# Attention features in row tiles, heads in column tiles, one reciprocal for a whole row block

## The chip, the cores and the metric

The kernel runs on all 8 cores of one Trainium2 chip. Each core computes one of the 8 batch entries (1024 tokens of 128 channels) alone, and no core talks to another. The metric is device microseconds of the slowest core.

A core has a matrix engine (PE, with its weight loads listed apart as PEld), a vector engine (DVE), an activation engine (ACT), a general engine (POOL), and a queue that issues transfers (SP). Each works through its own list of instructions in order and waits on semaphores. Matrix results go to eight banks of 128 x 512 numbers, from which DVE and ACT read. All data here is 32-bit; an ordinary fp32 matrix product is listed as two instructions, so "x8" in a row on PE is four products.

## The reference, cut to what matters

Four layers follow one another, each normalised going in and coming out: random-feature linear attention (A), a gated feed-forward with a shift (B), a linear recurrence (C), a mixture of experts (R for its router, X for its experts). The change lies in A:

```
q, k, v = split(layernorm(x) @ w_qkv.T)          # 16 heads of 8 channels
q, k = rope(q), rope(k)
phi(t) = exp(t @ sorf_features - sum(t * t) / 2) / sqrt(32)     # 32 features a head
S     = einsum('chlm,chld->chmd', phi(k), v);  sum_k = sum(phi(k), over tokens)
numer = einsum('chlm,chmd->chld', phi(q), S)
denom = maximum(einsum('chlm,chm->chl', phi(q), sum_k), 1e-6)
x = x + layernorm((numer / denom[..., None]) @ w_out.T)
```

## The kernel before, in words

Every engine's list is written out by hand in `build`, call by call; a call is one step on one engine for one block, and its name ends in the engine. A table `BANK` says which bank a step's result takes, and `take` makes a step wait until the bank's last reader is done.

Layer A works on two blocks of four token tiles (index a), from the head sums on in four blocks of two tiles (index c). For each block PE projects queries, keys and, with pairs of channels swapped, both again (L443, L450); DVE multiplies by cosine and sine and adds (`a_cos_dve`, `a_sin_dve`, `a_rope_dve` L490) and ACT squares (`a_squares_act` L466). The rotated channels and the squares go into one tile `lsq`, laid out so that one product over 128 rows gives the features of eight heads: half of the rows are rotated channels, the other half squares.

`a_keys_pe` (L506) makes the features of one key tile, two products of 256 columns in one bank, and `a_keys_act` (L512) takes their exponential. `a_state_pe` (L525, L529) sums features against values and against ones, four groups of 32 output rows each, into one bank over all eight tiles. DVE masks the sum, PE transposes it, DVE copies it (L536, L546, L552). `a_queries_pe` (L563) makes features of queries, 512 columns a product, `a_queries_act` (L568) their exponential. `a_heads_pe` (L585) multiplies, with 128 tokens as rows of the result, eight products of 36 columns for a c: 32 numerators and 4 denominators. `a_divide_dve` clips the 32 denominators of a token (L594), takes reciprocals (L596) and multiplies (L599); PE transposes the quotient (L608), ACT copies it (L613), `a_out_pe` (L621) projects it.

Layers B, C and R follow for each c: statistics on DVE (L281, L285), the root on POOL (L299, L301), the normalisation on DVE (L307), a transposition on PE (L324), a copy on ACT, then products, then `ln_add` on DVE (L316). The recurrence runs over the four c in order (`c_scan_dve` L753, L758). X begins when the router's input of c = 0 is there: `x_hidden_pe` (L925 to L928) and `x_down_pe` (L964) go through 14 pieces of the hidden width for three blocks of tiles (two, four and two tiles), with ACT (L934), DVE (L942) and POOL (L951) between them. The hidden results share three banks.

On POOL, the steps `split_lo_pool` (L411) make the low parts of the expert weights out of the high parts that ACT makes (`split_hi_act` L405).

Of the kernel before, what the change touches and what calls it, by code (L numbers as in the profile page):

```python
# [14 lines left out]
P = 128  # L15
B, L, D = 8, 1024, 128
NT = L // P
TA = 4
# [12 lines left out]
ND = GR + GH  # L31
# [45 lines left out]
    ("lin", 0, 0): 5, ("lin", 0, 1): 4, ("swap", 0, 0): 0, ("swap", 0, 1): 0, ("t", 0): 2, ("v", 0): 6,  # L77
    ("lin", 1, 0): 1, ("lin", 1, 1): 4, ("swap", 1, 0): 7, ("swap", 1, 1): 3, ("t", 1): 7, ("v", 1): 7,
}
BANK = {  # L80
    ("st", 0): 6, ("sorf", 0): 6, ("sorf", 1): 1,
# [3 lines left out]
    ("num", 0): 2, ("num", 1): 6, ("num", 2): 7, ("num", 3): 1,  # L85
# [20 lines left out]
def build(nc, x, consts, wqkv, halves, rope, mats, wg, wu, wd, out):  # L106
    ctx = ExitStack()
    with ctx:
# [52 lines left out]
        sbd = sb("sbd", [P, NG, ND])  # L161
        den = sb("den", [P, TC * NG, GH])
        otk = sb("otk", [P, TC, D])
# [66 lines left out]
        a_np, a_max, a_den, a_o = sem("a_np"), sem("a_max"), sem("a_den"), sem("a_o")  # L230
        a_ot, a_otc, a_y = sem("a_ot"), sem("a_otc"), sem("a_y")
# [253 lines left out]
        def a_rope_dve(dve, a, w):  # L485
            dve.wait_ge(a_cos[w], a + 1)
            dve.wait_ge(a_sin[w], a + 1)
            for k in range(2):
                r = slice(k * HP, (k + 1) * HP)
                ins = dve.tensor_tensor(block_a(lsq[r, w, k, :], a), rot[r, w, :], swp[r, w, :], ALU.add)  # L490
            ins.then_inc(a_rope[w], 1)
# [5 lines left out]
        def a_keys_pe(pe, i):  # L497

            a = i // TA
            after(pe, s_sorf_v, 4)  # L500
            after(pe, a_rope[KEYS], a + 1)
            after(pe, a_sq[KEYS], a + 1)
            k0 = BANK["kf", i]
            take(pe, k0, a_ke, i + 1)
            for k in range(2):
# [4 lines left out]
        def a_keys_act(act, i):  # L510
            act.wait_ge(a_kf, i + 1)
            act.activation(kphi[:, i, :, :].rearrange("p g f -> p (g f)"), banks[BANK["kf", i]][:, :],  # L512
                           ACT.Exp).then_inc(a_ke, 1)

        def a_state_pe(pe, i):
# [3 lines left out]
            after(pe, a_ke, i + 1)  # L519
# [21 lines left out]
        def a_state_transpose_pe(pe):  # L541
            k = BANK["st", 0]
            after(pe, a_sm, 1)
            take(pe, k, a_state, 2)
# [4 lines left out]
        def a_state_dve(dve):  # L549
            z = banks[BANK["st", 0]]  # L550
            dve.wait_ge(a_st, 1)
            dve.tensor_copy(sbd[:, :, 0:GR], z[:, 0:P].rearrange("p (g v) -> p g v", g=NG)).then_inc(a_state, 1)  # L552
            dve.tensor_copy(sbd[:, :, GR:ND], z[:, P:2 * P].rearrange("p (g h r) -> p g h r", g=NG, h=GH)[:, :, :, 0]  # L553
                            ).then_inc(a_state, 1)

        def a_queries_pe(pe, a, g):
# [4 lines left out]
            k, f = divmod(g, NG // 2)  # L561
            take(pe, BANK["qf", a, g], a_qe, NG * a + g + 1)
            pe.matmul(banks[BANK["qf", a, g]][:, :], feat[:, k, f * P:(f + 1) * P], block_a(lsq[:, QUERIES, k, :], a),  # L563
                      start=True, stop=True).then_inc(a_qf, 1)
# [11 lines left out]
        def a_heads_pe(pe, c, q):  # L576

            k, i = BANK["num", c], c * TC + q
            after(pe, a_state, 2)
            after(pe, a_qe, NG * (i // TA + 1))  # L580
            if q == 0:
                take(pe, k, a_o, c + 1)
            for g in range(NG):
                z = (q * NG + g) * ND
                ins = pe.matmul(banks[k][:, z:z + ND], tile(qphi[:, g, :], i), sbd[:, g, :], start=True, stop=True)  # L585
            if q == TC - 1:
                ins.then_inc(a_np, 1)
# [1144 lines left out]
```

## Time and profile before

| | us |
|---|---|
| median of 3 runs | 149.74 |
| lowest, highest of them | 149.28, 167.77 |
| profiled execution | 148.98 |
| its span on the slowest core | 147.2 |
| spans of the eight cores | 145.4 to 147.2 |
| busy PE, PEld, DVE, ACT, POOL | 135.2, 104.7, 89.0, 63.8, 82.4 |

The profiled execution's own time is 1.8 us above the span of its slowest core. Busy time of PE counts each product's way through the array too, so that products that follow each other closely overlap in it: rates on PE are read from the distance between starts, not from the durations. The highest of the three runs stands apart from the other two.

### The profile page before, as it was taken

To read this page: it belongs to the slowest core of one execution; us is meant where nothing else is said; L and a number is where in the kernel's file an instruction comes from. 1 tells how busy PE (TensorE), PEld (TensorE's weight loads), DVE (VectorE), ACT (ScalarE), POOL (GpSimd) and SP (SyncE) were. 2 spreads that over 40 slices of the span, in tenths; PEclk is the share of its full clock that TensorE was granted. 3 is DMA by queue.
4 is the path that set the end of the run, shared out by engine and by line. 5 is a ranking of instruction groups with operands and counts; after the bars stand their busy time and mean duration, and the time that the engine had idled before them with its cause. 6 is when DMAs were issued, how large, how long until landed. Compare 5 with 4: busy or idle time off the path is not lost.

```text
span 147.2 us, 2498 instructions; the slowest of 8 cores (145.4 to 147.2 us)
## 1 busy us (share of the span) xinstructions
PE 135.2 (92%) x834; PEld 104.7 (71%) x834; DVE 89.0 (60%) x326; ACT 63.8 (43%) x177; POOL 82.4 (56%) x120
## 2 busy tenths in 40 slices
PE   6669999999989997989999999999999999999950
PEld 2235575896847985769899988877578677599930
DVE  0675896002982799987999972995156644433701
ACT  4013577784137345647554363434432431374220
POOL 0651000059825457674958998714749975279711
PEclk9955999999999999999999999999999999999996
DMA  5899960000000000000000000000000000000211
GB/s 81 220 340 288 322 241 2 4 0 4 0 0 2 0 4 2 0 0 0 2 4 0 0 0 4 0 2 0 0 0 0 0 4 0 0 2 0 71 36 36
DMA packets 2716, 6.16 MB, mean 42 GB/s; under 512 B 272, under 2 KB 1296, under 8 KB 2704
## 3 DMA queue, kind: packets, MB, share of 16 engines
q1 hardware_dynamic: 2704, 6.01, 13.6%
q8 instruction: 6, 0.10, 0.3%
q14 instruction: 6, 0.05, 0.1%
HBM read 5.49 MB, written 0.52 MB: 41 GB/s over the span
## 4 chain that ended last, share of the span: by engine, by line
PE 76%; DVE 8%; ACT 5%; POOL 3%; issue 2%; DMA 2%; POOLq 1%; DVEq 0%; ACTq 0%
PE bank L964 16%; PE bank L925 9%; PE bank L928 9%; PE bank L926 9%; PE bank L506 5%; PE bank L563 4%; PE bank L450 3%; PE bank L443 2%; DMA xres<-x 2%; PE bank L585 2%; PE bank L324 2%; PE bank L458 2%; PE bank L978 1%; PE bank L743 1%; DVE xres L316 1%
## 5 line engine op out<-in xcount | busy, mean ns | idle before, releaser
L942 DVE TENSOR_TENSOR kphi<-bank,wg_st 128x256 f32<-128x256 f32 (+3 forms) x42 | 21.3, 509 | 24.0 <-PE bank L928 17.8
L951 POOL TENSOR_TENSOR kphi<-kphi,wu_st 128x256 f32<-128x256 f32 (+1 forms) x33 | 29.6, 925 | 8.4 <-ACT wu_st L891 7.6
L934 ACT ACTIVATE wg_st<-bank 128x256 f32<-128x256 f32 (+3 forms) x42 | 18.9, 456 | 26.3 <-PE bank L928 23.3
L964 PE MATMUL bank<-kphi,wd_sb 128*128 128x256 f32 (+3 forms) x84 | 28.9, 451 | 0.0
L925 PE MATMUL bank<-xh,wg_lo 128*128 128x256 f32 (+3 forms) x42 | 17.4, 414 | 0.1
L925 PE MATMUL bank<-xh,wu_lo 128*128 128x256 f32 (+3 forms) x42 | 17.0, 405 | 0.0
L964 PEld LDWEIGHTS bank<-kphi,wd_sb 128*128 128x128 f32 (+1 forms) x84 | 14.4, 189 | 2.8 <-issue 1.4
L411 POOL TENSOR_TENSOR wu_lo<-wu_st,wu_hi 128x440 fp32r<-128x440 f32 x4 | 4.5, 1126 | 19.6 <-ACT wu_hi L405 19.6
L928 PE MATMUL bank<-xl,wg_hi 128*128 128x256 f32 (+3 forms) x42 | 13.5, 321 | 0.0
L928 PE MATMUL bank<-xl,wu_hi 128*128 128x256 f32 (+3 forms) x42 | 13.4, 319 | 0.0
L926 PE MATMUL bank<-xh,wu_hi 128*128 128x256 f32 (+3 forms) x42 | 13.4, 318 | 0.0
L926 PE MATMUL bank<-xh,wg_hi 128*128 128x256 f32 (+3 forms) x42 | 13.3, 318 | 0.0
L845 POOL TENSOR_TENSOR ew<-euler,ew 128x16 f32<-128x16 f32 x4 | 11.6, 2902 | 2.3 <-DVE ew L838 2.3
L925 PEld LDWEIGHTS bank<-xh,wg_lo 128*128 128x128 f32 (+1 forms) x42 | 7.8, 187 | 2.4 <-DVE kphi L942 1.1
L926 PEld LDWEIGHTS bank<-xh,wg_hi 128*128 128x128 f32 (+1 forms) x42 | 7.9, 188 | 1.4 <-issue 1.0
L585 PEld LDWEIGHTS bank<-sbd,qphi 128*128 128x128 f32 x64 | 7.8, 192 | 1.4 <-DVE sbd L553 0.5
L925 PEld LDWEIGHTS bank<-xh,wu_lo 128*128 128x128 f32 (+1 forms) x42 | 7.8, 187 | 1.4 <-ACT wg_st L934 0.5
L292 ACT ACTIVATE yb<-bank 128x128 f32<-128x128 f32 x24 | 6.4, 277 | 5.6 <-PE bank L776 2.5
L926 PEld LDWEIGHTS bank<-xh,wu_hi 128*128 128x128 f32 (+1 forms) x42 | 7.9, 187 | 1.3 <-issue 0.7
L928 PEld LDWEIGHTS bank<-xl,wg_hi 128*128 128x128 f32 (+1 forms) x42 | 7.8, 186 | 0.7
L928 PEld LDWEIGHTS bank<-xl,wu_hi 128*128 128x128 f32 (+1 forms) x42 | 7.8, 186 | 0.7
L563 PE MATMUL bank<-lsq,feat 128*128 128x512 f32 x16 | 7.7, 605 | 0.6 <-DVE lsq L490 0.6
(167 smaller groups left out, 294.3 us busy)
## 6 DMA issues: line engine op xcount, KB each, us to landing
cos_sin<-rope SPq DMA_DIRECT2D x2, 512.0 KB, 7.2
wd_sb<-wd SPq DMA_DIRECT2D x1, 896.0 KB, 15.0
wg_st<-wg SPq DMA_DIRECT2D x1, 880.0 KB, 10.8
wu_st<-wu SPq DMA_DIRECT2D x1, 880.0 KB, 13.3
xres<-x SPq DMA_DIRECT2D x4, 128.0 KB, 4.7
out<-xres SPq DMA_DIRECT2D x4, 128.0 KB, 1.8
wqkv_sb<-wqkv SPq DMA_DIRECT2D x1, 320.0 KB, 5.6
mats_sb<-mats SPq DMA_DIRECT2D x1, 320.0 KB, 8.7
```

The costliest lines, as they stand in the source:

```text
L292: ins = act.activation(yb[:, i, :], y(i), ACT.Square, scale=D ** -0.5, accum_out=ln.mv[:, i, 1:2])
L506: ins = pe.matmul(banks[k0][:, k * HM:(k + 1) * HM], tile(lsq[:, KEYS, k, :], i), feat[:, k, :], start=True, stop=True)
L563: pe.matmul(banks[BANK["qf", a, g]][:, :], feat[:, k, f * P:(f + 1) * P], block_a(lsq[:, QUERIES, k, :], a), start=True, stop=True).then_i ...
L585: ins = pe.matmul(banks[k][:, z:z + ND], tile(qphi[:, g, :], i), sbd[:, g, :], start=True, stop=True)
L845: pool.tensor_tensor(ew[:, s, :], euler[:, :].rearrange("p (t e) -> p t e", t=TC), ew[:, s, :], ALU.pow).then_inc(r_exp, 1)
L925: pe.matmul(y, lo[:, c], xh[:, x_cols(b)], start=True, stop=False)
L926: pe.matmul(y, hi[:, c], xh[:, x_cols(b)], start=False, stop=False)
L928: pe.matmul(y, hi[:, c], xl[:, x_cols(b)], start=False, stop=True).then_inc(x_u if up else x_g, 1)
L934: act.activation(sil[0:m, n % SIL_RING, 0:x_wide(b)], banks[hidden_bank(b, k, 0)][0:m, 0:x_wide(b)], ACT.Silu).then_inc(x_sil, 1)
L942: dve.tensor_tensor(gc[0:m, n % GU_RING, 0:x_wide(b)], banks[hidden_bank(b, k, 1)][0:m, 0:x_wide(b)], sil[0:m, n % SIL_RING, 0:x_wide(b)], ...
L951: pool.tensor_tensor(z, z, cw[:, x_cols(b)], ALU.mult).then_inc(x_gc, 1)
L964: pe.matmul(banks[Y_BANK][:, 0:x_wide(b)], wd_sb[0:m, j, :], gc[0:m, n % GU_RING, 0:x_wide(b)], start=(k == 0), stop=(k == NJ - 1)).then_i ...
```

## The change

Five things change.

- The tile `lsq` is laid out anew: all 128 rotated channels in one part, all 128 squares in the other, so that squares and sums are one instruction of 128 partitions each instead of two of 64.
- Features of keys and queries are made in four row tiles: a product reads 32 rows (four heads) and gives 128 columns of weights, four such products write four different banks, and the part of the squares is added to the part of the rotated channels in a second pass. `a_keys_pe` is now called once per block of four tiles and fills four banks, one for each group of heads.
- The head sums turn round: features are now what streams, the state is the weight, in four column tiles of 32 (`a_heads_pe`), and numerators (bank "num") and denominators (bank "dn") come as channels by tokens, each denominator repeated for its head's eight channels.
- `a_divide_dve` takes the reciprocal of 128 x 256 denominators straight from the bank, then clips and multiplies in one instruction, and writes what L613 wrote. The transposition L608 and the copy L613 are gone.
- The lists of all engines and the table of banks are written anew throughout.

```
         def a_squares_act(act, a, w):
 
             act.wait_ge(a_swap[w], a + 1)
-            z = banks[BANK_A["swap", a, w]]
-            for k in range(2):
-                ins = act.activation(block_a(lsq[(1 - k) * HP:(2 - k) * HP, w, k, :], a), z[k * HP:(k + 1) * HP, :], ACT.Square)
-            ins.then_inc(a_sq[w], 1)
+            act.activation(block_a(lsq[:, w, 1, :], a), banks[BANK_A["swap", a, w]][:, :], ACT.Square).then_inc(a_sq[w], 1)
...
-        def a_keys_pe(pe, i):
-
-            a = i // TA
+        def a_keys_pe(pe, a):
+
             after(pe, s_sorf_v, 4)
             after(pe, a_rope[KEYS], a + 1)
             after(pe, a_sq[KEYS], a + 1)
-            k0 = BANK["kf", i]
-            take(pe, k0, a_ke, i + 1)
-            for k in range(2):
-                ins = pe.matmul(banks[k0][:, k * HM:(k + 1) * HM], tile(lsq[:, KEYS, k, :], i),
-                                feat[:, k, :], start=True, stop=True)
-            ins.then_inc(a_kf, 1)
...
+            for g in range(NG):
+                take(pe, BANK["kf", a, g], a_ke, NG * a + g + 1)
+            for q, i in enumerate(tiles_a(a)):
+                for part in range(2):
+                    for g in range(NG):
+                        r, k, f = slice(g * GR, (g + 1) * GR), g // 2, g % 2
+                        ins = pe.matmul(tile(banks[BANK["kf", a, g]], q), tile(lsq[r, KEYS, part, :], i),
+                                        feat[r, k if part == 0 else 1 - k, f * P:(f + 1) * P],
+                                        start=(part == 0), stop=(part == 1))
+                        if part == 1 and q == TA - 1:
+                            ins.then_inc(a_kf, 1)
...
+        def a_queries_pe(pe, a):
...
+            for part in range(2):
+                for g in range(NG):
+                    r, k, f = slice(g * GR, (g + 1) * GR), g // 2, g % 2
+                    ins = pe.matmul(banks[BANK["qf", a, g]][:, :], feat[r, k if part == 0 else 1 - k, f * P:(f + 1) * P],
+                                    block_a(lsq[r, QUERIES, part, :], a), start=(part == 0), stop=(part == 1))
+                    if part == 1:
+                        ins.then_inc(a_qf, 1)
...
+        def a_heads_pe(pe, c):
+
+            after(pe, a_state, 1)
+            after(pe, a_qe, NG * (c * TC // TA + 1))
+            for part, name, done in ((1, "dn", a_dp), (0, "num", a_np)):
+                take(pe, BANK[name, c], a_o, c + 1)
+                for g in range(NG):
+                    r = slice(g * GR, (g + 1) * GR)
+                    ins = pe.matmul(banks[BANK[name, c]][r, 0:WC], sbd[:, part, r], block_c(qphi[:, g, :], c),
+                                    start=True, stop=True)
+                ins.then_inc(done, 1)
 
         def a_divide_dve(dve, c):
...
+            dve.wait_ge(a_dp, c + 1)
+            after(dve, a_o, c)
+            dve.reciprocal(den[:, :], banks[BANK["dn", c]][:, 0:WC]).then_inc(a_den, 1)
             dve.wait_ge(a_np, c + 1)
...
+            dve.scalar_tensor_tensor(out=block_c(ot, c), in0=den[:, :], scalar=1.0 / DEN_EPS,
+                                     in1=banks[BANK["num", c]][:, 0:WC], op0=ALU.min, op1=ALU.mult).then_inc(a_o, 1)
```

Line numbers of the changed kernel differ from those before. On PE, from the first key features to the first sums of the state, the list was (L506 key features, L458 values, L563 query features, L525 and L529 the state):

```order
L506 MATMUL bank<-feat,lsq 128x256 x2
L458 MATMUL bank<-wqkv_sb,xta 128x128 x4
L506 MATMUL bank<-feat,lsq 128x256 x4
L563 MATMUL bank<-lsq,feat 128x512 x3
L506 MATMUL bank<-feat,lsq 128x256 x10
L525 MATMUL bank<-kphi,vals 32x128 x4
L529 MATMUL bank<-kphi,ones 32x128 x4
```

Now, in the same place (L500 key features, L456 values, L521 and L525 the state):

```order
L500 MATMUL bank<-feat,lsq 128x128 x32
L456 MATMUL bank<-wqkv_sb,xta 128x128 x4
L500 MATMUL bank<-feat,lsq 128x128 x32
L521 MATMUL bank<-kphi,vals 32x128 x4
L525 MATMUL bank<-kphi,ones 32x128 x4
```

The 16 products of 256 columns are 64 products of 128 columns over 32 rows each, and the query features of the first block moved behind the first four tiles of the state.

On DVE, from the first quotient (`a_divide_dve` for c = 0) to the first statistics for layer B, the list was:

```order
L594 TENSOR_SCALAR den<-bank 128x32
L596 RECIPROCAL den<-den 128x32
L599 TENSOR_TENSOR otk<-bank,den 128x256
L474 TENSOR_TENSOR rot<-bank,cos_sin 128x512
L490 TENSOR_TENSOR lsq<-rot,swp 64x512 x2
L594 TENSOR_SCALAR den<-bank 128x32
L596 RECIPROCAL den<-den 128x32
L599 TENSOR_TENSOR otk<-bank,den 128x256
L316 SCALAR_TENSOR_TENSOR xres<-bank,out_a_r,xres 128x128 x2
L281 BN_STATS in_b_st<-xres 128x6 x2
```

Now the piece from the first reciprocal to the first normalisation for layer B reads:

```order
L591 RECIPROCAL den<-bank 128x256
L594 SCALAR_TENSOR_TENSOR xta<-den,bank 128x256
L483 TENSOR_TENSOR lsq<-rot,swp 128x512
L591 RECIPROCAL den<-bank 128x256
L594 SCALAR_TENSOR_TENSOR xta<-den,bank 128x256
L314 SCALAR_TENSOR_TENSOR xres<-bank,out_a_r,xres 128x128 x2
L279 BN_STATS in_b_st<-xres 128x6 x2
L283 BN_AGGR in_b_mv<-in_b_st 128x2 x2
L393 TENSOR_SCALAR blh_sb<-cst 32x1
L394 TENSOR_SCALAR skip_sb<-cst 128x128
L305 TENSOR_SCALAR xn<-xres,in_b_mv,in_b_r 128x128 x2
```

The quotient takes two instructions in place of three, its reciprocal runs over 256 numbers of a partition in place of 32, and the last cosine product moved ahead of the first quotient.

## Rows read from the trace of the kernel before

**Rows 1.** The page, parts 1, 2 and 4: busy time, granted clock, chain shares.
```profile
PE 135.2 (92%) x834; PEld 104.7 (71%) x834; DVE 89.0 (60%) x326; ACT 63.8 (43%) x177; POOL 82.4 (56%) x120
...
PEclk9955999999999999999999999999999999999996
...
PE 76%; DVE 8%; ACT 5%; POOL 3%; issue 2%; DMA 2%; POOLq 1%; DVEq 0%; ACTq 0%
```

**Rows 2.** Stretches: length, then busy us (instructions) of PE, PEld, DVE, ACT, POOL; clock.
```profile
8.00:16.00 8.00, 7.38 (x23) 4.41 (x24) 5.71 (x22) 2.13 (x4) 1.85 (x4) 0.57 1.02 306
...
41.00:46.00 5.00, 4.40 (x15) 2.25 (x15) 3.19 (x12) 2.86 (x11) 1.87 (x4) 1.00 0.00 2
...
75.00:85.00 10.00, 10.00 (x74) 9.40 (x72) 9.67 (x36) 4.20 (x15) 7.84 (x15) 1.00 0.00 0
...
100.00:120.00 20.00, 20.00 (x89) 14.51 (x88) 10.04 (x20) 7.38 (x18) 14.69 (x13) 1.00 0.00 0
```

**Rows 3.** Chain of waits from 23 to 70 us: start, us, what (instructions).
```profile
25.64 4.32 PE bank L506 x20
...
43.95 1.97 ACT qphi L568 x4
...
49.94 0.82 PE bank L585 x8
```

**Rows 4.** Timeline of PE up to 30 us: start, us, what.
```profile
9.92 2.05 PE L450 MATMUL bank<-xta,wqkv_sb 128*128 128x512 f32 x2 [0.16 <-ACT xta L436]
...
19.42 1.03 PE L506 MATMUL bank<-feat,lsq 128*128 128x256 f32 x4
```

**Rows 5.** Timeline of PE from 30 to 58 us.
```profile
29.88 0.43 PE L525 MATMUL bank<-kphi,vals 128*32 128x128 f32 x8
...
32.97 0.40 PE L525 MATMUL bank<-kphi,vals 128*32 128x128 f32 x8
33.18 0.40 PE L529 MATMUL bank<-kphi,ones 128*32 128x128 f32 x8
33.52 1.13 PE L563 MATMUL bank<-lsq,feat 128*128 128x512 f32 x2
...
35.56 1.87 PE L585 MATMUL bank<-sbd,qphi 128*128 128x36 f32 x16
...
46.88 0.41 PE L324 MATMUL bank<-cst,xn 128*128 128x128 f32 x2
```

**Rows 6.** Groups on ACT by line and shape: busy us, mean ns, idle before.
```profile
L512 ACT ACTIVATE kphi<-bank 128x512 f32<-128x512 f32 x8 | 4.6, 610 | 1.8 <-PE bank L506 1.8
```

**Rows 7.** Timeline of ACT up to 70 us: the last exponential of keys.
```profile
31.74 0.65 ACT L512 ACTIVATE kphi<-bank 128x512 f32<-128x512 f32 x1
```

**Rows 8.** Groups on DVE by line and shape: busy us, mean ns, idle before.
```profile
L490 DVE TENSOR_TENSOR lsq<-rot,swp 64x512 f32<-64x512 f32 x8 | 6.1, 766 | 0.3
L482 DVE TENSOR_TENSOR swp<-bank,cos_sin 128x512 f32<-128x512 f32 x4 | 2.8, 689 | 2.1 <-ACT lsq L466 2.1
...
L599 DVE TENSOR_TENSOR otk<-bank,den 128x256 f32<-128x256 f32 x4 | 1.7, 424 | 0.1
...
L596 DVE RECIPROCAL den<-den 128x32 f32<-128x32 f32 x4 | 1.4, 353 | 0.1
...
L594 DVE TENSOR_SCALAR den<-bank 128x32 f32<-128x32 f32 x4 | 0.7, 180 | 0.0
...
L858 DVE RECIPROCAL low<-low 128x2 f32<-128x2 f32 x4 | 0.6, 158 | 0.0
```

**Rows 9.** Timeline of DVE up to 68 us: marks of the path to the experts.
```profile
53.77 0.61 DVE L316 SCALAR_TENSOR_TENSOR xres<-yb,out_b_r,xres 128x128 f32<-128x128 f32 x2 [0.16 <-POOL out_b_r L301]
...
59.65 0.68 DVE L758 TENSOR_TENSOR_SCAN hs<-swp,bank 32x256 f32<-32x256 f32 x1
...
66.01 0.60 DVE L307 TENSOR_SCALAR xn<-xres,in_r_mv,in_r_r 128x128 f32<-128x128 f32 x2
```

**Rows 10.** Timeline of PE from 58 to 72 us: the first expert product.
```profile
67.74 0.36 PE L925 MATMUL bank<-xh,wg_lo 128*128 128x256 f32 x1
```

More of the change, by code:

```diff
@@ L502, in a_keys_pe, with a_keys_act @@
             after(pe, a_sq[KEYS], a + 1)
-            k0 = BANK["kf", i]
-            take(pe, k0, a_ke, i + 1)
-            for k in range(2):
-                ins = pe.matmul(banks[k0][:, k * HM:(k + 1) * HM], tile(lsq[:, KEYS, k, :], i),
-                                feat[:, k, :], start=True, stop=True)
-            ins.then_inc(a_kf, 1)
[L510 to L513, printed above, removed]
+            for g in range(NG):
[9 more added lines that the diff above has]
+                            ins.then_inc(a_kf, 1)
+        def a_keys_act(act, a, g):
+            act.wait_ge(a_kf, NG * a + g + 1)
+            act.activation(kphi[:, a * TA:(a + 1) * TA, g, :],
+                           banks[BANK["kf", a, g]][:, :].rearrange("p (t f) -> p t f", t=TA), ACT.Exp).then_inc(a_ke, 1)
         def a_state_pe(pe, i):
@@ L518, in a_state_pe @@
             after(pe, a_v, i // TA + 1)
-            after(pe, a_ke, i + 1)
+            after(pe, a_ke, NG * (i // TA + 1))
             if i == 0:
@@ L543, in a_state_transpose_pe @@
             after(pe, a_sm, 1)
-            take(pe, k, a_state, 2)
+            take(pe, k, a_state, 1)
             for q in range(2):
@@ L560, in a_queries_pe @@
             after(pe, a_sq[QUERIES], a + 1)
[L561 to L564, printed above, removed]
+            for g in range(NG):
+                take(pe, BANK["qf", a, g], a_qe, NG * a + g + 1)
+            for part in range(2):
[5 more added lines that the diff above has]
+                        ins.then_inc(a_qf, 1)
         def a_queries_act(act, a, g):
@@ L572, in silu_table_act @@
             act.activation(warm[:, 1:2], mhalf[:, 0:1], ACT.Silu)
[L576 to L587, printed above, removed]
+        def a_heads_pe(pe, c):
[3 more added lines that the diff above has]
+                take(pe, BANK[name, c], a_o, c + 1)
+                for g in range(NG):
+                    r = slice(g * GR, (g + 1) * GR)
+                    ins = pe.matmul(banks[BANK[name, c]][r, 0:WC], sbd[:, part, r], block_c(qphi[:, g, :], c),
+                                    start=True, stop=True)
+                ins.then_inc(done, 1)
@@ L596, in a_divide_dve @@
-            dve.reciprocal(den[:, :, :], den[:, :, :]).then_inc(a_den, 1)
             dve.wait_ge(a_den, c + 1)
-            after(dve, a_ot, c)
-            dve.tensor_tensor(flat(otk[:, :, :]).rearrange("p (g h d) -> p g h d", g=TC * NG, h=GH),
-                              nd[:, :, 0:GR].rearrange("p g (h d) -> p g h d", h=GH),
-                              den[:, :, :].unsqueeze(3).broadcast_to([P, TC * NG, GH, DH]), ALU.mult).then_inc(a_o, 1)
-        def a_heads_transpose_pe(pe, c):
-            k = BANK["ot", c]
-            after(pe, a_o, c + 1)
-            take(pe, k, a_otc, c + 1)
-            for q in range(TC):
-                ins = pe.transpose(tile(banks[k], q), otk[:, q, :], ident)
-            ins.then_inc(a_ot, 1)
@@ L617, in a_out_pe @@
             after(pe, s_proj, 3)
-            after(pe, a_otc, c + 1)
+            after(pe, a_o, c + 1)
             take(pe, k, out_a.done, c + 1)
@@ L1161, in _ @@
             a_state_pe(pe, 3)
+            a_queries_pe(pe, 0)
             a_state_pe(pe, 4)
@@ L1596, in _ @@
-            r_scores_dve(dve, 1)
-            r_lo_dve(dve, 2)
-            x_product_dve(dve, 0, 13)
+            x_product_dve(dve, 0, 0)
+            c_in_dve(dve, 2)
+            x_product_dve(dve, 0, 1)
+            r_scores_dve(dve, 0)
+            x_product_dve(dve, 0, 2)
+            c_scan_dve(dve, 1)
+            x_product_dve(dve, 0, 3)
+            c_scan_dve(dve, 2)
+            x_product_dve(dve, 0, 4)
+            r_top_dve(dve, 0)
+            x_product_dve(dve, 0, 5)
+            x_product_dve(dve, 0, 6)
@@ new lines, in _ @@
+            c_add_dve(dve, 1)
+            r_stats_dve(dve, 1)
+            x_product_dve(dve, 0, 7)
+            c_add_dve(dve, 2)
+            x_product_dve(dve, 0, 8)
+            r_stats_dve(dve, 2)
+            x_product_dve(dve, 0, 9)
+            r_in_dve(dve, 1)
+            x_product_dve(dve, 0, 10)
+            r_in_dve(dve, 2)
+            x_product_dve(dve, 0, 11)
+            b_product_dve(dve, 3)
+            r_lo_dve(dve, 1)
+            b_ystats_dve(dve, 3)
+            r_lo_dve(dve, 2)
```

453 lines of the change are left out of this document (196 added, 257 removed), and 32 rows, old and new, of the table BANK.

## The prediction

> **What bounds the kernel now.** I read the page first: PE is busy 92% of the span and has 76% of the chain that ended last [rows 1]. Then the stretches: between 100 and 120 us PE is busy all 20 us, between 75 and 85 us PE all 10 and DVE 9.67 [rows 2]. So from the first expert product at 67.74 us [rows 10] to the end PE works without a rest. This change takes no work from that part, so the part only moves: what counts is how much earlier the first expert product starts. Before it the timelines show two pieces. Up to 33.6 us PE works through projections, features and state, one behind the other: the key features follow each other until the state starts at 29.88, and the head sums start at 35.56 [rows 5]. From there to 67.74 a chain of small steps (quotient, normalisations, layers B and C of block c = 0) goes from engine to engine, and the order of the lists decides.
>
> **The change, part by part.** I follow the chain of the new lists by hand, with durations of rows.
>
> *Start.* The same nine jobs on PE stand before the first key features, now from 9.92 to 19.42 [rows 4]; only one small one moved ahead of them. The first projection took 2.05 us in the stretch with a granted clock of 0.57 [rows 2, 4]; another job falls into it now. I take 18.9 for the start; 18.4 and 19.4 are the ends.
>
> *Key features.* Now 20 instructions, five tiles, take 4.32 us: 0.86 a tile, 3.46 a block of four [rows 3]. After, a block is 8 rounds (four tiles, two parts) of four products of 128 columns, in four row tiles. The trace has no row tiles. The nearest rows are the state's column tiles: four products of 128 columns side by side. Its last tile starts 3.09 us after the first, seven tiles later: 0.44 us a tile of two such rounds, 0.22 a round [rows 5]. By that a block costs 8 x 0.22 = 1.75. The other end: all weight loads in line. The head sums stream only 36 columns but load 128 columns of weights: eight instructions in 0.82 us, 0.1025 each [rows 3]. A block's 64 instructions would take 6.6. I take 1.75, as the state's rows are four independent tiles of the same width. Both blocks: 3.4 us less on PE.
>
> *Query features.* Four products of 512 columns a block become two rounds of four; by the state's rate, four times as wide, 2 x 0.87 = 1.75 in place of 3.5. Weight loads in line would be 16 x 0.1025 = 1.64, so they hide either way.
>
> *Squares and sums.* The two halves of 766 ns (L490) become one instruction of 128 partitions, for which L482 (689) is the row [rows 8]; the two halves of a square become one of the length of L512, 610 [rows 6]. That takes one half from DVE and one from ACT, four times each. By DVE's new list the sums of key block 1 end at 21.4 us.
>
> *Exponentials.* Keys of block 0 run from 18.9 to 20.65, values to 21.5, keys of block 1 to 23.3. Then ACT paces: up to the last exponential of keys it has 13 instructions of its new list (eight exponentials, one copy, four of the high parts), each 0.49 us behind the other (the four of L568) [rows 3], so 20.7 + 13 x 0.49 = 27.1, in place of 31.74 + 0.65 = 32.4 [rows 7]. Four tiles of state follow, 1.75: 28.85 in place of 33.58 [rows 5]. ACT needs 8 more (four exponentials of queries, one square, three high parts): 31.0. The head sums start at about 31.1 in place of 35.56: **4.4 us earlier**.
>
> A rule stands against this. The Trainium skill, TensorEngine Tiling (Array Packing), Key Properties, says that a change of tiling mode drains the engine. Here the mode changes some 15 times, and twice now. The rows disagree: the last products of the state start at 33.18, and the first full-width product behind them starts at 33.52 [rows 5], no later than the next round would have. I price a change at nothing.
>
> *Head sums.* Sixteen products of 36 columns for two c took 16 x 0.1025 = 1.64 us a c; now two rounds of four 256-column products, by the state's rate 0.88. The transposition and ACT's copy go.
>
> *Quotient.* Clip, reciprocal and product now take 180 + 353 + 424 ns [rows 8]. The product's successor costs the same 424. The reciprocal now runs over 256 numbers. From 2 to 32 numbers it grew from 158 to 353 ns [rows 8], 6.5 ns a number; along that line 256 cost 1.8 us. Lower end: 0.42, as any other instruction over 256 (L599) [rows 8]; upper end: eight times 353, 2.8. I take 1.8, since the line passes through both rows. A quotient then costs 2.2 us of DVE in place of 0.96, four times, all ahead of the path's own steps in DVE's list.
>
> The skill's page VectorE: DVE Perf Modes, in the part on what is physically there per lane, says that the reciprocal is an iterative divide with a repeat count of 8. At 0.96 GHz that would be an estimate of 2.1 us for 256, and four quotients would take 1.3 us more than in my sum; the rows give a smaller slope.
>
> *From head sums to the experts.* DVE: reciprocal 0 from 31.9 (behind sine and cosine of queries 1), product to 34.15, sums of queries to 34.85, second quotient to 37.1. PE: query features of block 1 from 34.9 to 36.65; ACT: three exponentials, the squares of output 1, the fourth exponential, to 39.4; PE: head sums of c = 2, to 40.3. Then b_transpose for c = 0 starts at 40.4 in place of 46.88 [rows 5]: 6.5 us earlier. DVE's third and fourth quotients stand between that and the sum of layer B, which ends at 48.5 in place of 54.38 [rows 9]: 5.9. The scan of c = 0 now stands behind the statistics of c = 3 and the sum of c = 1 (1.5 us): it starts at 55.2 in place of 59.65: 4.4. The router's normalisation ends at 61.9 in place of 66.6, the first expert product starts at 63.0 in place of 67.74 [rows 9, 10]: **4.7 us earlier**. So what the quotients cost is what the gone transpositions and the freer list gave.
>
> *Experts.* One value step of layer B, two products of 128 columns, moved behind the start; at 0.22 each, as long as a round of the state, PE has 0.45 more to do there. DVE has the same steps to do, in another order, and at 75 to 85 us no rest to spare [rows 2]; I cost that at nothing, and at 1.5 us for the range. POOL's four low parts that moved late end before 63.
>
> **Sum.** 4.7 - 0.45 = 4.25 us. A hand chain leaves out hops between engines; "issue" has 2% of the chain [rows 1], 0.65 of 32 us. That leaves 3.6: 148.98 - 3.6 = 145.4 against the profiled execution. That one is 0.3 below the lowest and 0.76 below the median of the runs shown, so I write 145.7.
>
> **Rivals.**
> *A, row tiles don't overlap.* If weight loads of different row groups go in line, keys cost 13.1 us in place of 3.5, all of it on the path: the expert start moves from 63.0 to 72.6, and the time is about 155. For it: no row here shows row tiles, and loads of 128 columns pace the head sums now. Against: in the state's rows eight loads and eight products go by in 0.22 us. It decides from 55 ns an instruction (no gain left) and makes the kernel slower by 2% from about 80.
> *B, a dearer reciprocal.* At its upper end of 2.8 us four quotients take 4 us more on the path: 149.5. Half-way, at 2.3, it is 147.5. For it: the row at 2 numbers may be a floor that every small instruction has; against: the line through both rows needs no floor.
> *C, the lower clock.* PE was at 0.57 between 8 and 16 us [rows 2], after it had rested; two slices of the page are at 5 tenths, the level of 1.2 GHz [rows 1], 7.4 us. After the change PE rests some 1.8 us before the first output and again before the head sums of c = 2. If the clock falls there for as long, some 4 us of products on the path take twice: 149.5. Against: from 41 to 46 us it rested 0.6 us and kept a clock of 1.00 [rows 2].
> *D, the experts give it back.* With DVE full, another order can cost PE 1.5 to 3 us: 147.5 to 148.5.
>
> **How the numbers follow.** Chances: forecast 0.53, A 0.14, B 0.11, C 0.10, D 0.12. The forecast's own range is 143.5 to 147. For the range of 8 in 10 I take in B, C and D: 143.4 to 150.2; out stay A and a reciprocal that costs next to nothing. About 2% is what a measurement can tell from no change: faster is below 146.7. Faster: 0.43 of the forecast's 0.53, and 0.03 of B and D: 0.46. Slower: 0.12 of A, 0.02 each of B and C, 0.01 of D: 0.17. Same: the rest, 0.37.
>
> **What would show it.** Key features of a block in 1.75 us on PE's timeline (A: 3.5 to 6.6). The last key exponential at about 27, with ACT's instructions close behind each other. RECIPROCAL 128x256 near 1.8 us. The first head sums at 31, the first transposition for B at 40, the first expert product at 63. The clock row all 9 from slice 5 on (C). From the first expert product to the last, as long as before plus 0.45 (D). Wrong would be the forecast if the head sums start early and the expert product doesn't, or if the features take longer than now.

## The result, and the profile after

The changed kernel took 147.74 and 147.81 us, against 149.28 to 149.74: a ratio of 0.9883, 95% interval 0.9846 to 0.992. It is about 1.2% faster, 1.7 us, and the forecast was 4.0 us from the median shown. (Its other runs, 160.15 to 163.24, and the 167.77 of the kernel before are left out, as in such runs the cores of one die show a lower mean clock than the others.) The profiled execution took 147.81 us, its slowest core a span of 146.0.

The page after, engines and granted clock, then the chain by engine and its first lines (beside [rows 1]):

```profile
PE 128.4 (88%) x938; PEld 94.5 (65%) x938; DVE 92.1 (63%) x317; ACT 59.5 (41%) x169; POOL 81.8 (56%) x120
...
PEclk9999999999965999999999999999999999999996
...
PE 67%; DVE 11%; DMA 7%; POOL 3%; SPq 3%; ACT 3%; issue 2%; POOLq 1%; DVEq 0%; ACTq 0%
PE bank L946 17%; PE bank L907 9%; PE bank L910 9%; PE bank L908 9%; DMA mats_sb<-mats 7%; PE bank L500 3%; PE bank L560 3%; DVE den L591 2%; DVE xres L314 2%; PE bank L322 2%; PE bank L521 2%; PE bank L960 1%; ACT qphi L567 1%; PE bank L583 1%; PE bank L525 1%
```

Two things in it are new. The clock row has a 6 and a 5 in slices 12 and 13, 40 to 47 us; before, its two 5s stood at 8 to 15 us, on the slowest core of that execution. And a transfer, `mats`, has 7% of a chain in which all transfers had 2%.

Each core's span and mean clock tell that the cores no longer agree:

```profile
core 0: 143.2 us, clock 0.967
core 1: 144.4 us, clock 0.957
...
core 3: 142.9 us, clock 0.979
core 4: 144.4 us, clock 0.955
core 5: 146.0 us, clock 0.967
```

The program's time is that of the slowest, so I read a quick core beside it. PE's timeline of core 0 (start, us, line, operation, tile, count, idle time before and its releaser): key features, first head sums, first output, head sums of c = 2, transposition for layer B, first expert product.

```profile
18.89 2.07 PE L500 MATMUL bank<-feat,lsq 32*128 32x128 f32 x64
...
32.07 1.93 PE L583 MATMUL bank<-qphi,sbd 128*32 128x256 f32 x32 [0.19 <-ACT qphi L567]
35.20 0.68 PE L603 MATMUL bank<-mats_sb,xta 128*128 128x128 f32 x4 [1.20 <-DVE xta L594]
...
40.54 1.07 PE L583 MATMUL bank<-qphi,sbd 128*32 128x256 f32 x16 [1.74 <-ACT qphi L567]
41.54 0.44 PE L322 MATMUL bank<-cst,xn 128*128 128x128 f32 x2
...
63.45 0.36 PE L907 MATMUL bank<-xh,wg_lo 128*128 128x256 f32 x1
```

The same marks on core 5, the slowest:

```profile
18.62 2.07 PE L500 MATMUL bank<-feat,lsq 32*128 32x128 f32 x64 [1.96 <-DVE rot L469]
...
32.41 1.93 PE L583 MATMUL bank<-qphi,sbd 128*32 128x256 f32 x32 [0.19 <-ACT qphi L567]
...
40.88 1.93 PE L583 MATMUL bank<-qphi,sbd 128*32 128x256 f32 x16 [1.74 <-ACT qphi L567]
42.74 0.69 PE L322 MATMUL bank<-cst,xn 128*128 128x128 f32 x2
44.11 1.19 PE L652 MATMUL bank<-xs,mix_now 128*128 128x256 f32 x2 [0.68 <-ACT xs L633]
...
66.29 0.36 PE L907 MATMUL bank<-xh,wg_lo 128*128 128x256 f32 x1
```

Core 5 starts the features 0.27 us before core 0; at the experts it is 2.84 us behind. It loses 0.86 between head sums and transposition (10.33 against 9.47) and 1.64 between transposition and experts (23.55 against 21.91), and 0.61 ahead of the head sums: its first four tiles of the state take 2.51 us in place of 1.88, with a stop of 0.5 us in the middle for which the trace shows no wait. The head sums of c = 2 show what happens behind them: 1.93 us for the same 16 products that took 1.07 (the same waits, 1.74 us, stand before both). The stretch of 40 to 47 us, core 0, then core 5, then core 1 (busy time and count of PE, PEld, DVE, ACT, POOL; granted clock):

```profile
40.00:47.00 7.00, 5.66 (x56) 3.90 (x56) 5.86 (x18) 2.68 (x9) 4.38 (x8) 1.00 0.00 0
...
40.00:47.00 7.00, 5.44 (x27) 3.43 (x28) 4.52 (x12) 1.99 (x7) 4.52 (x8) 0.56 0.00 1
...
40.00:47.00 7.00, 6.29 (x30) 4.84 (x22) 4.17 (x11) 1.57 (x4) 3.02 (x5) 0.53 0.00 0
```

Six cores (1, 2, 4, 5, 6, 7) fell to 0.50, the level of 1.2 GHz, for about 7 us; cores 0 and 3 stayed at 2.4 GHz. On the five ordinary ones the experts start at 64.5 to 64.6; without the fall they would, by core 0's distances, at about 62.1 (such a core appears in the runs below).

Why did core 5 also start late, at a clock of 1.00 between 8 and 16 us? DVE's timeline of core 5:

```profile
13.31 0.85 DVE L356 TENSOR_TENSOR feat<-sorf_c,cst 64x256 f32<-64x256 f32 x2 [1.52 <-DMA feat<-halves]
...
16.19 0.42 DVE L367 TENSOR_REDUCE proj_mean<-mats_sb 128x2 f32<-128x256 f32 x1 [0.71 <-DMA mats_sb<-mats]
...
17.19 0.68 DVE L483 TENSOR_TENSOR lsq<-rot,swp 128x512 f32<-128x512 f32 x1
```

The changed lists put two steps that need a transfer, the feature scales and the centring of the output weights (`centre_outputs_dve`), ahead of the rotation sum of the first keys. Before, they stood behind it (L490, then L358 and L369 on the slowest core of that execution), and no core waited for either transfer:

```profile
15.11 1.39 DVE L490 TENSOR_TENSOR lsq<-rot,swp 64x512 f32<-64x512 f32 x2
...
17.06 0.85 DVE L358 TENSOR_TENSOR feat<-sorf_c,cst 64x256 f32<-64x256 f32 x2
...
18.88 0.41 DVE L369 TENSOR_REDUCE proj_mean<-mats_sb 128x2 f32<-128x256 f32 x1
```

Now two such waits on core 5, 1.52 and 0.71 us, lie ahead of the rotation sum, and PE rests 1.96 us ahead of the key features. On four cores the scales waited 0.5 to 1.5 us; the centring waited on core 5 alone. It is the centring that counts: with it moved back (below), a core that waited 1.87 us for the scales still started its features at 16.40.

### The profile page after: what moved, and what is told of

The parts are those of the page before. It is cut to its first block, busy times and chain, and to the rows that moved or that the text cites. A ratio compares the mean times of both kernels' runs of the same rounds, so it can differ in the third digit from the quotient of the medians.

```text
span 146.0 us, 2689 instructions; the slowest of 8 cores (142.9 to 146.0 us)
## 1 busy us (share of the span) xinstructions
PE 128.4 (88%) x938; PEld 94.5 (65%) x938; DVE 92.1 (63%) x317; ACT 59.5 (41%) x169; POOL 81.8 (56%) x120
## 4 chain that ended last, share of the span: by engine, by line
PE 67%; DVE 11%; DMA 7%; POOL 3%; SPq 3%; ACT 3%; issue 2%; POOLq 1%; DVEq 0%; ACTq 0%
PE bank L946 17%; PE bank L907 9%; PE bank L910 9%; PE bank L908 9%; DMA mats_sb<-mats 7%; PE bank L500 3%; PE bank L560 3%; DVE den L591 2%; DVE xres L314 2%; PE bank L322 2%; PE bank L521 2%; PE bank L960 1%; ACT qphi L567 1%; PE bank L583 1%; PE bank L525 1%
## 5 line engine op out<-in xcount | busy, mean ns | idle before, releaser
L946 PE MATMUL bank<-kphi,wd_sb 128*128 128x256 f32 (+3 forms) x84 | 29.2, 450 | 0.0
L907 PE MATMUL bank<-xh,wg_lo 128*128 128x256 f32 (+3 forms) x42 | 18.1, 430 | 0.0
L946 PEld LDWEIGHTS bank<-kphi,wd_sb 128*128 128x128 f32 (+1 forms) x84 | 14.3, 190 | 3.1 <-issue 1.4
L409 POOL TENSOR_TENSOR wg_lo<-wg_st,wg_hi 128x440 fp32r<-128x440 f32 x4 | 4.4, 1131 | 17.0 <-ACT wg_hi L403 17.0
L322 PE MATMUL bank<-cst,xn 128*128 128x128 f32 x24 | 5.3, 304 | 2.5 <-DVE xn L305 2.4
L591 DVE RECIPROCAL den<-bank 128x256 f32<-128x256 f32 x4 | 7.0, 1739 | 0.0
```

Of the source, the lines that this page charges most:

```text
L322: ins = pe.transpose(tile(banks[k], q), xn[:, i, :], ident)
L409: pool.tensor_tensor(lo[:, s], st[:, s], hi[:, s].bitcast(F32), ALU.subtract).then_inc(s_lo[n], 1)
L591: dve.reciprocal(den[:, :], banks[BANK["dn", c]][:, 0:WC]).then_inc(a_den, 1)
L907: pe.matmul(y, lo[:, c], xh[:, x_cols(b)], start=True, stop=False)
L946: pe.matmul(banks[Y_BANK][:, 0:x_wide(b)], wd_sb[0:m, j, :], gc[0:m, n % GU_RING, 0:x_wide(b)], start=(k == 0), stop=(k == NJ - 1)).then_i ...
```

## The experiments

All ratios are to the kernel before, run on the same chip. "First expert product" and the other marks are read from PE's timeline of each core, as above.

**Fill the rests.** Bank 2 is free there; `zeros` is what the warm-up multiplies.

```
+        def fill_pe(pe, n):
+            for _ in range(n):
+                pe.matmul(banks[2][:, :], zeros[:, 0:P], zeros[:, :], start=True, stop=True)
...
+            fill_pe(pe, 5)
             a_out_pe(pe, 0)
...
+            fill_pe(pe, 7)
             a_heads_pe(pe, 2)
             b_transpose_pe(pe, 0)
+            fill_pe(pe, 2)
             b_key_pe(pe, 0)
```

> The changed kernel with bfloat16 products of zeros, into a bank that nobody reads then, put into three rests of TensorE: 5 ahead of the first output product, 7 ahead of the head sums of c = 2, 2 ahead of layer B's key product of c = 0. Theory, the lower clock: in the changed kernel the granted clock fell to 0.50 between about 40 and 47 us on six of eight cores because TensorE rested there. With the rests filled it stays at 1.00 on all cores, the way from the transposition for layer B to the first expert product takes 21.9 us on every core (as on the two that kept the clock; 24.0 on the others), and the time falls by about 2 us, to 145.7 (ratio to the kernel before about 0.974). Rival, the fall has another cause, or costs nothing at the end: the clock falls as before or the expert product starts no earlier, and the time is 147.8 or up to 0.5 more, since a filler that is still running delays the work behind it.

Measured: 0.9815, 0.9771 to 0.9859; six runs from 145.37 to 147.61. PE's timeline of core 6, then the stretch of 40 to 47 us on core 1:

```profile
38.31 1.67 PE L998 MATMUL bank<-zeros 128*128 128x512 bf16 x7
40.21 1.07 PE L583 MATMUL bank<-qphi,sbd 128*32 128x256 f32 x16 [0.23 <-ACT qphi L567]
...
40.00:47.00 7.00, 6.40 (x59) 4.09 (x58) 5.98 (x18) 2.56 (x9) 4.36 (x8) 1.00 0.00 0
```

All eight cores now show 1.00 from 40 to 47 us, and on six of them the experts start 21.9 us behind the transposition; cores 3 and 6 needed 22.5 and 22.6, with a second fall between 48 and 56 us (0.81 and 0.89). The time fell by half of what was expected, and the interval overlaps that of the change (0.9846 to 0.992), so the time alone doesn't show a gain; the clock and the way from transposition to experts do. The profiled execution is the quickest of the six, 145.37, and can't tell what held the others. But even its slowest core, 6 (143.6), is one whose DVE waited for the centring's transfer ahead of the rotation sum, so that its features started at 18.56 at a full clock:

```profile
16.13 0.42 DVE L367 TENSOR_REDUCE proj_mean<-mats_sb 128x2 f32<-128x256 f32 x1 [1.45 <-DMA mats_sb<-mats]
```

**One rest alone.** The 7 fillers ahead of `a_heads_pe(pe, 2)`, no others.

> The changed kernel with fillers in one rest alone: 7 bfloat16 products of zeros ahead of the head sums of c = 2, where TensorE rested 1.74 us. If that longest rest is what brings the clock down, the granted clock stays at 1.00 between 40 and 47 us on all cores, as with three rests filled, and the time equals that kernel's (146.9, ratio 0.9815). If the sum of the rests does it, some cores still fall to 0.50 there, and the time lies between 146.9 and 147.8.

Measured: 0.9795, 0.9737 to 0.9852, and 1.00 on all eight cores from 40 to 47 us; core 1:

```profile
40.00:47.00 7.00, 5.93 (x56) 3.93 (x56) 6.26 (x18) 2.37 (x10) 4.30 (x9) 1.00 0.00 0
```

Filling the rest ahead of the head sums of c = 2 is enough. That this rest brings the fall at 40 us is shown: in the profiled executions of all seven kernels with the new head sums and five or seven fillers there, every core kept 1.00 from 40 to 47 us, and in the three without (the change, and below the centring later alone and the copies alone) six, five and six cores fell.

**Centring later**, alone and with the fillers (5, 7, 2).

```
             a_cos_dve(dve, 0, KEYS)
-            centre_outputs_dve(dve)
             a_rope_dve(dve, 0, KEYS)
...
             a_rope_dve(dve, 0, QUERIES)
+            centre_outputs_dve(dve)
```

> The changed kernel with VectorE's centring of the output weights (three instructions, 1.0 us, and a wait for their transfer, 0.7 us on the slowest core) moved behind the rotation sums of both blocks of keys and of the first queries. Theory: it stands on the way to the key features, so these start 1.0 us earlier on ordinary cores and up to 1.7 earlier on the core that waited for the transfer; head sums and first expert product follow by as much: 146.1 to 146.8. Rival: ScalarE's exponentials and their pacing set the end of the features, and the key features start earlier but the head sums don't: 147.6 or more.

Measured: 0.9844, 0.98 to 0.9888, an interval that overlaps that of the change. In its trace no core waits for that transfer ahead of the features. But these start at 16.4 to 17.9 on the ordinary cores, as in the changed kernel (16.6 to 17.6): PE's own projections end then, so the 1.0 us is not there to be had, and only the wait of a late transfer goes. Four cores fell to 0.50 and one for a part, and the slowest core (146.5) is one of them whose clock was low at the start too.

> Both edits together: the fillers and the centring moved back. If both theories hold and they add up, 144.4 to 145.0; if an earlier start only makes TensorE rest longer at the wait that follows, no better than the fillers alone, 145.7.

Measured: 0.9748, 0.9717 to 0.978; median 145.44, its four runs between 145.32 and 145.97. This interval lies clear of the change's, as that of neither edit alone does. The slowest core of a run now has a span of 143.5 to 144.2 us, against 143.6 to 145.8 with the fillers alone. With the fall at 40 us and the late transfer gone, the kernel has the time that I had forecast (145.7); the three cores that lose nothing start the experts at 61.6 to 62.2, the two that start at the low clock at 63.45 and 63.69. (The other three fell between 48 and 56 us, to 0.80 to 0.83, and are not the slowest.)

**Reciprocals priced.** First without fillers, then with them (5, 7, 2, and 5 ahead of layer C's first transposition).

```
-            dve.reciprocal(den[:, :], banks[BANK["dn", c]][:, 0:WC]).then_inc(a_den, 1)
+            dve.tensor_copy(den[:, :], banks[BANK["dn", c]][:, 0:WC]).then_inc(a_den, 1)
```

> The changed kernel with each of the four reciprocals of 128x256 replaced by a plain copy of the same shape; the division by the denominators is left out of the computation. It prices the reciprocals on the path: 1.74 us each against about 0.42. Theory, all four are on the path, as the prediction summed them: the transposition for layer B starts 2.6 us earlier and the first expert product 3.5 to 5 earlier, 143 to 144.5. Rival, other waits take over (ScalarE's exponentials of the second block of queries gate the head sums of c = 2): the first expert product comes at most 2 us earlier, 145.8 or more.

Measured: 0.9763, 0.9705 to 0.982, still with falls on six cores. From head sums to transposition: 8.15 us on core 1 (9.47 in the changed kernel), so 1.3 us and not the 2.6 of the theory. Behind the transposition core 1 gained nothing, but its clock fell there, to 0.79 between 48 and 56 us.

> Copies in place of the four reciprocals (the division is left out of the computation) together with fillers ahead of the first output, the head sums of c = 2, layer B's first key product and layer C's first transposition, so that the clock is 1.00 in both arms of the comparison. Without fillers, the copies brought the transposition for layer B 1.32 us earlier behind the head sums (8.15 against 9.47) on the core that kept its clock, and no more behind that. Theory, two of the four reciprocals are on the path, one ahead of the transposition and the fourth between layer B's statistics and sum: 2.6 us in all, the first expert product 28.8 us behind the head sums against 31.4. Rival: one only, 30.1.

Measured: 0.9688, 0.964 to 0.9735; the clock 1.00 on all cores from 30 to 66 us. The group of line 591, changed kernel and this one (busy us, mean ns):

```profile
L591 DVE RECIPROCAL den<-bank 128x256 f32<-128x256 f32 x4 | 7.0, 1739 | 0.0
```

```profile
L591 DVE COPY den<-bank 128x256 f32<-128x256 f32 x4 | 1.6, 406 | 0.0
```

DVE has 5.4 us less to do, and the experts start 30.35 us behind the head sums in place of 31.38: 1.0 us, and nearer to the rival. Most of the reciprocals' time is not on the path. Of the 1.0, 0.3 lies ahead of the transposition (9.13 for 9.47) and 0.7 behind it (21.22 for 21.91), a gain that the fall on core 1 would have hidden in the run before. The fillers themselves hold back the head sums of c = 2 here; without them 1.3 lay ahead of the transposition. So the path's own part is between 1.0, measured, and 2.0, an estimate from the 1.3 of the one run and the 0.7 of the other.

**The fourth quotient later**, on a kernel with fillers (5, 5, 2, and 5 ahead of layer C's first transposition), the centring later, and ScalarE's fourth exponential moved ahead of the squares.

```
-            a_squares_out_act(act, 1)
             a_queries_act(act, 1, 3)
+            a_squares_out_act(act, 1)
```

> Fillers and the centring moved back, as in the fastest kernel so far, with two more edits: five more fillers in the rest ahead of layer C's first transposition (1.39 us, behind which four of eight cores fell to 0.50 for a part of the stretch from 48 to 56 us, by 0.5 to 1.0 us each), and ScalarE's fourth exponential of queries 1 ahead of the squares of output 1. Theory: the clock stays at 1.00 through 66 us on all cores, and the head sums of c = 2 start up to 0.6 us earlier: ratio 0.970, 144.7. Rival: the slowest core is the one with the late start, whose clock never fell, and the head sums of c = 2 wait for VectorE's normalisation anyway: ratio 0.975 as without these edits.

Measured: 0.9772, 0.9712 to 0.9831. The clock stays at 1.00 behind 30 us on all cores, as the theory said (with fillers and centring alone three of eight cores had fallen, not four). The exponential brought the transposition 0.38 us nearer to the head sums (9.09) and put the experts 0.5 farther behind it (22.45), so the rival is right on it. The slowest core started its features at 19.64, after a low clock at the start.

```
-            a_divide_dve(dve, 3)
             b_add_dve(dve, 0)
             c_stats_dve(dve, 0)
+            a_divide_dve(dve, 3)
...
-            a_out_pe(pe, 3)
             b_gate_pe(pe, 1)
             b_value_pe(pe, 1)
+            a_out_pe(pe, 3)
```

> The kernel of the run before with the fourth quotient (1.72 + 0.42 us on VectorE, between layer B's statistics and sum of c = 0) moved behind layer C's statistics of c = 0, and the output product of c = 3 and its squares moved back with it on TensorE and ScalarE. Theory: the quotient delays the sum of layer B of c = 0 by what it is longer than the wait for GpSimd's root (about 0.9 us), so some 1.2 us come off the way to the first expert product: ratio 0.962. Rival: blocks c = 2 and 3 follow behind, and the experts, whose order is fixed, wait for them later: no more than 0.3 us.

Measured: 0.9854, 0.9809 to 0.99. The intervals of this and the kernel that it was built on overlap; the traces, both at a clock of 1.00 behind 30 us, tell them apart. DVE's timeline of core 3:

```profile
46.48 0.62 DVE L314 SCALAR_TENSOR_TENSOR xres<-yb,out_b_r,xres 128x128 f32<-128x128 f32 x2 [1.14 <-POOL out_b_r L299]
...
47.82 1.73 DVE L591 RECIPROCAL den<-bank 128x256 f32<-128x256 f32 x1
```

Without the quotient DVE waits 1.14 us there for GpSimd's root, and the quotient then stands in front of the next block's steps: experts 24.0 us behind the transposition, 1.6 more, which is worse than the rival too. Its old place was the better one of the two.

**Old head sums in the new kernel**, twice; the sums of 36 columns, small quotients, transpositions and copies of the kernel before, in the new lists.

> The changed kernel's features in row tiles, its banks and lists, but with head sums, quotient, transposition and copy as in the kernel before (36 columns a group, 128 features of weights, three small quotient steps, two transpositions and a copy for each c). It prices the second half of the change alone. By the prediction's sums the new quotient costs DVE 1.24 us a c and the transpositions and freer lists give that back: the head sums start where they do in the changed kernel (32.07 on a core whose clock is 0.60 or less between 8 and 16 us), the transposition for layer B comes 11.3 us behind them as before (9.5 in the changed kernel), the first expert product 20.9 behind that (21.9 in the changed kernel): 64.3, 0.8 later than 63.45. Rival: the reciprocals of whole rows cost more than they give, and the old quotient in the new lists is faster, the first expert product at 62.5 or earlier on such a core.

Measured: 1.0655, 1.0594 to 1.0716. This was my order, not the change: the first output stood behind the queries, and DVE waited for it (core 4); the clock fell on all eight cores besides.

```profile
41.53 0.61 DVE L317 SCALAR_TENSOR_TENSOR xres<-bank,out_a_r,xres 128x128 f32<-128x128 f32 x2 [5.74 <-POOL out_a_r L302]
```

> The features of the changed kernel with head sums, quotient, transposition and copy of the kernel before, this time with these steps in the order that the kernel before had them in (first transposition behind the first half of the head sums of c = 1, first output ahead of the queries of block 1, its squares ahead of their exponentials), and 7 fillers ahead of the head sums of c = 2. The first such mixture had the output behind the queries, and VectorE waited 5.74 us for it: its 159.4 us priced my order, not the change. Theory: at a clock of 1.00 the transposition for layer B follows the first head sums after 11.3 us, as before (9.5 in the changed kernel), and the first expert product that after 21 to 22: about 1 to 2 us later than in the changed kernel with the clock kept, ratio 0.985 to 0.995. Rival: the old quotient is as good, the transposition follows after 9.5 us or less: ratio 0.98.

Measured: 1.0273, 1.0222 to 1.0323, slower than expected. On the three cores that kept their clock that far the transposition comes 10.6 us behind the head sums, 1.15 more than with the new ones; the rest of the loss is falls of the clock and waits behind the transposition (24.9 to 25.0 us to the experts) in lists made for other steps. So the second half is worth about 1.15 us as far as the transposition; what it is worth at the end stays open, as that needs lists of its own.

**A longer warm-up in the kernel before** (`WARM_UP = 15` in place of 12).

> The kernel before with 15 warm-up products of zeros in place of 12. On the core that ended last in its profiled execution the granted clock was 0.57 between 8 and 16 us, and its key features started 1.5 us behind the other cores'. Theory: the rest between warm-up and first transform brings that, a longer warm-up bridges it, no core is below 0.79 there, and the slowest core is like the others: ratio 0.990. Rival: the rests are longer than three products cover (0.64 us of up to 2.2): some cores fall all the same, ratio 0.998 or more.

Measured: 0.9963, 0.9929 to 0.9997. No core is below 0.79 between 8 and 16 us, as the theory said, but the slowest core still started its features at 18.83. On that core, 7, DVE waited 2.47 us for the second piece of its input (at most 1.56 on the others), and the first projection started at 10.09 (8.88 to 9.61) and took 2.04 us (1.10). The longer warm-up makes the low clock rarer at the start; it doesn't take away late transfers.

**All together** (fillers 5, 7, 2 and 5; centring later; 15 warm-up products; the first high parts of the expert weights behind six of the eight exponentials of keys, since with the fillers 5, 5, 2 and 5 ScalarE had waited 2.13 us for their transfer on core 4).

> The changed kernel with the fillers (5, 7, 2 and 5 ahead of layer C's first transposition), the centring moved back, 15 warm-up products, and ScalarE's first high parts (which waited 2.1 us for their weights on one core, ahead of the fourth exponential of keys) behind the exponentials. Theory: each takes one way out of being the last core: ratio 0.965 to 0.970, 144.2 to 145.0. Rival: a core with several late transfers or the clock's fall at the start remains in each execution: ratio 0.975, as with fillers and centring alone.

Measured: 0.9686, 0.965 to 0.9722, by runs from 144.48 to 145.22 us: faster than both kernels, and within the theory's range. Its interval still touches that of fillers and centring alone, so what the last edits add is not clear of the noise. The page's clock row of its slowest core:

```profile
PEclk9999999999999999999999999999999999999997
```

All features start between 16.2 and 17.2. The head sums start 14.0 to 14.9 us behind them (13.2 on core 0 of the changed kernel): on the slowest core ScalarE waits 1.66 us there for the experts' weights, the next limit on that core.

## Why the prediction was wrong, step by step

On core 0, which kept its clock and started where the forecast had it, the chain kept within 1.2 us of the sum at every mark; forecast first, measured second:

```
key features start                18.9   18.89
last exponential of keys ends     27.1   27.30
first head sums                   31.1   32.07
transposition for layer B         40.4   41.54
layer B's sum of c = 0 ends       48.5   49.48
scan of c = 0 starts              55.2   55.59
first expert product              63.0   63.45
```

The start on the slowest core before, 67.74 [rows 10], was that of a core with a low clock at its start, and core 0 after is such a core (0.60 between 8 and 16 us): like for like 4.3 us were gained of 4.7. Its span of 143.2 with 1.8 us around it makes 145.0, where the forecast had 145.4 as against the profiled execution before: the 0.65 that I took off for hops happens to cover the 0.45 by which the chain came late, which is luck.

On core 5, which set the time, the experts start 3.3 us later than forecast: 2.5 by the clock, 0.6 by the stop in the state, 1.0 by the head sums that come late on every core (below), less 0.8 from its start and the rest of the chain. That its features start at 18.62, near the 18.9 of the sum, is luck as well: the sum had a low clock there, and core 5 had a full clock and a late transfer.

- **The step that failed is the clock.** The forecast took it as kept through the rests that the change leaves; its fall was rival C, with the two places and the cause named, and I gave it 0.10, by one stretch of before that had rested 0.6 us at 1.00 [rows 2]. After the change two rests of 1.20 and 1.74 us stand there, and six of eight cores fell. The rival's price was over-sized: 2.5 us on the cores that fell, not 4.
- **A step was left out**: the change moves the feature scales and the centring ahead of the rotation sum of the keys, two steps that wait for transfers. I followed the order and took the transfers as landed, because no row of before waits for them. On ordinary cores this is hidden; core 5, on which it isn't, is the slowest.
- **The slowest of eight** joins both: the cores that lost by the clock alone have spans of 144.3 to 144.4 us, core 5 with both losses 146.0. I summed one core.
- *Row tiles*: they overlap, rival A fell. Inside a block the rounds follow each other after 0.22 us, as forecast (20 instructions, two and a half rounds, between 19.44 and 20.00). Yet a block took 2.00 us from start to start (18.89 to 20.89), 0.25 more than the sum had.
- *Change of tiling mode*: priced at nothing, and that was wrong. The values' eight instructions stand between the two key blocks; first core 0 after, then the slowest core before:

```profile
20.89 1.16 PE L456 MATMUL bank<-wqkv_sb,xta 128*128 128x128 f32 x8
21.98 2.07 PE L500 MATMUL bank<-feat,lsq 32*128 32x128 f32 x64
```

```profile
20.28 1.05 PE L458 MATMUL bank<-wqkv_sb,xta 128*128 128x128 f32 x8
21.17 1.89 PE L506 MATMUL bank<-feat,lsq 128*128 128x256 f32 x8
```

  They take 1.09 us from start to start where the mode changes on both sides of them, and 0.89 where it doesn't. By the starts of single instructions on core 0, the first one in a new mode comes about 0.1 us late and the next up to 0.1 late again: 0.13 to 0.22 a change, 1.3 us for the seven changes from 18.89 to 29.67, against 0.34 for two before. Rows 5 had it too: a round behind 33.18 would be 33.40, and the product started at 33.52. The drain that the Trainium skill names (TensorEngine Tiling (Array Packing), Key Properties) is borne out by these starts.
- *Head sums 0.97 late*: ScalarE doesn't pace all the way. PE works without a rest from 18.89 to 29.67, with 1.0 us more of changes than in the kernel before; the last exponential of keys is 0.2 late, and ScalarE's square of the second queries waits 0.70 us for their projection on PE, which stands behind the state's last tiles. By this sum the changes of mode make up the miss; that is argued from the starts, as no run takes them out.
- *Reciprocal*: 1.74 us, forecast 1.8. The repeat count in the Trainium skill, VectorE: DVE Perf Modes (First, the fixed hardware budget), gave an estimate of 2.1; the measured 6.8 ns a number decides. Where rival B put each dearer reciprocal on the path four times, the runs put 5.4 us of DVE's work at 1.0 to 2.0 on it.
- *Experts*: 73.5 us from the start of the first product to that of the last down product (L946) on core 5, 73.2 before (L964, core 2): 0.3 more, forecast 0.45. Rival D fell.

## What to carry to other kernels

When a change makes the path shorter by taking work from TensorE, list the rests that it leaves ahead of each wait, and treat a fall of the clock there as likely, not as a rival at one in ten; a few products of zeros in the longest rest gave the clock back here. When products change to smaller tiles, count the changes of mode on the path and price each by the starts of single instructions. When lists are written anew, look for each moved step that needs a transfer, and put it where the slowest core can wait for it. With eight cores sum the slowest: two small losses that hit different cores cost once, and on one core they add up.

## What the runs showed of the hardware

Rests of the same length, 1.20 and 1.74 us, left the clock at 2.4 GHz on two cores and brought it to 1.2 GHz for about 7 us on six, in one and the same execution; the two that kept it reached the rests about 1.2 us later than most of the others, but core 5, which fell, was later still. What decides is open; that filling the second rest suffices is shown. Seven products of bfloat16 zeros there kept the clock at 2.4 GHz. Four products of 32 rows and 128 columns run side by side in row tiles with 128-column weight loads, 64 instructions in 2.00 us, where loads in line at 0.1025 each [rows 3] would have taken 6.6. A change between row tiles, column tiles and the full width cost 0.13 to 0.22 us each on cores 0 and 3.
